# Absolute-value passes with their junk output in the convolution's weight buffer, and a new issue order on four engines

**Profiler page.** How to read it: one execution, slowest core, us unless ns; L and a number is a source line. 1 busy time by engine, 2 the same in 40 slices (tenths; PEclk the granted TensorE clock), 3 DMA queues, 4 the chain that set the end, 5 groups by cost and what they waited for, 6 DMA issues and landing times.

```text
span 208.1 us, 3205 instructions
## 1 busy us (share of the span) xinstructions
PE 187.7 (90%) x1061; PEld 109.9 (53%) x1061; DVE 128.9 (62%) x332; ACT 107.2 (51%) x239; POOL 69.1 (33%) x142
## 2 busy tenths in 40 slices
PE   0999899999999989998788899999999999688873
PEld 0665565554544545533645456735557545475562
DVE  0000266568745897576895678838856856887961
ACT  0000413914557537655129788777766548137852
POOL 1000199857710335300104301325341356306400
PEclk9999999999999999999999999999999999999999
DMA  6999999000000069900000000000000000000001
GB/s 193 426 395 246 393 400 396 19 2 5 0 0 2 0 222 424 403 13 0 0 0 3 2 0 2 0 3 0 0 0 0 3 2 0 0 3 0 0 25 38
DMA packets 5406, 18.82 MB, mean 90 GB/s; under 512 B 816, under 2 KB 2368, under 8 KB 4160
## 3 DMA queue, kind: packets, MB, share of 16 engines
q1 hardware_dynamic: 4432, 17.85, 23.0%
q10 hardware_dynamic: 960, 0.78, 1.3%
HBM read 18.31 MB, written 0.33 MB: 90 GB/s over the span
## 4 chain that ended last, share of the span: by engine, by line
PE 65%; DVE 13%; DMA 8%; ACT 4%; POOL 3%; issue 3%; SPq 1%; DVEq 0%; POOLq 0%; ACTq 0%
PE bank L417 54%; DMA x_sb<-in_xk 8%; PE bank L422 4%; PE bank L456 3%; SPq L378 1%; PE bank L667 1%; DVE stats L1154 1%; DVE prod L1224 1%; ACT pe L769 1%; DVE hmx L1449 1%; DVE prod L1204 1%; DVE sc L1205 1%; PE bank L434 1%; ACT kvb L769 1%; POOL rstd L1055 1%
## 5 line engine op out<-in xcount | busy, mean ns | idle before, releaser
L417 PE MATMUL bank<-tw,lnT 128*128 128x512 f32 x72 | 33.9, 595 | 0.0
L456 PE MATMUL bank<-cw_sb,x_sb 128*64 128x256 f32 (+1 forms) x180 | 22.5, 401 | 5.7 <-DMA x_sb<-in_xk 5.7
L417 PE MATMUL bank<-gu_sb,pe 128*128 128x512 f32 (+1 forms) x80 | 24.8, 499 | 0.6 <-ACT pe L769 0.6
L1154 DVE BATCH_NORM_STATS2 stats<-pe 128x6 f32<-128x256 f32 x18 | 7.4, 412 | 28.3 <-ACT pe L769 28.3
L1055 POOL TENSOR_TENSOR rstd<-veps,nhalf 128x1 f32<-128x1 f32 (+1 forms) x35 | 22.4, 639 | 2.9
L1054 POOL TENSOR_SCALAR veps<-mv 128x1 f32<-128x1 f32 (+1 forms) x35 | 9.5, 272 | 41.4 <-DVE mv L1155 41.2
L417 PE MATMUL bank<-cw_sb,x_sb 128*64 128x256 f32 (+1 forms) x180 | 21.3, 382 | 0.3 <-ACT pe L769 0.3
L783 ACT ACTIVATE lnT<-bank,fc 128x128 f32<-128x128 f32 x36 | 14.4, 456 | 10.8 <-PE bank L422 9.4
L456 PEld LDWEIGHTS bank<-cw_sb,x_sb 128*64 128x64 f32 (+1 forms) x180 | 12.8, 144 | 13.3 <-issue 6.4
L769 ACT ACTIVATE kvb<-bank 128x512 f32<-128x512 f32 (+1 forms) x23 | 13.0, 572 | 10.5 <-PE bank L417 10.5
L417 PEld LDWEIGHTS bank<-tw,lnT 128*128 128x128 f32 x72 | 12.7, 190 | 9.7 <-issue 9.5
(11 more groups left out here) (212 smaller groups left out, 338.1 us busy)
## 6 DMA issues: line engine op xcount, KB each, us to landing
x_sb<-in_xk SPq DMA_DIRECT2D x3, 1152.0 KB, 11.2
gu_sb<-in_moe_gu SPq DMA_DIRECT2D x2, 1024.0 KB, 16.1
x_sb<-in_moe_d SPq DMA_DIRECT2D x1, 1280.0 KB, 7.8
tw<-in_tokw SPq DMA_DIRECT2D x2, 512.0 KB, 20.0
tw<-in_tokw SPq DMA_DIRECT2D x1, 1024.0 KB, 22.5
x_sb<-in_ffg SPq DMA_DIRECT2D x1, 1024.0 KB, 5.1
x_sb<-in_ffu SPq DMA_DIRECT2D x1, 1024.0 KB, 9.8
x_sb<-in_ffd SPq DMA_DIRECT2D x1, 1024.0 KB, 11.8
```

Source lines behind the costliest of these rows:

```text
L417: return te.matmul(o, l, r, start=(c == 0), stop=(c == n - 1))
L456: last = te.matmul(bank[b][v * NB:(v + 1) * NB, cols], xs[0:r, c, v, t, 0, :], cw_sb[0:r, c, :], start=(c == 0 and t % 2 == 0), stop=(c == ...
L1154: link(ve.bn_stats(stats[0:r, i, :], src))
```

**Timings so far.**

| what | before |
|---|---|
| time, median of 3 runs (lowest to highest) | 209.65 us (209.6 to 210.06) |
| the profiled execution: its time, its span | 210.05 us, 208.1 us |
| TensorE busy with matmuls, share of the span | 187.7 us, 90% |
| VectorE, ScalarE, GpSimd busy | 128.9, 107.2, 69.1 us |
| chain of waits, TensorE's share | 65% |
| matmuls of ones | 106 records, 14.7 us |
| TensorE without a matmul in 62.4 to 80, 80 to 100, 100 to 120, 120 to 140 us | 0.8, 1.1, 3.0, 0.6 us |
| first ScalarE pass of `absB` starts | 109.4 us |

**Reference program.**

```python
pe = jax.lax.conv_general_dilated(pixel_values, conv_w, (PS, PS), 'VALID', ...)
...
def _weight_quant(w):
    scale = 1.0 / jnp.clip(jnp.mean(jnp.abs(w)), 1e-05)
    wq = jnp.clip(jnp.round(w * scale), -1.0, 1.0) / scale
    return w + jax.lax.stop_gradient(wq - w)
```

**Patch.** The junk output of `absB` now lies in `cw_sb`, the convolution's weights, in place of `kvb`, and its wait for the second `agg` is gone. The steps of all four engines stand in a new order (the lists of VectorE and GpSimd are left out here). Among the moves: ScalarE has `absB.0` and `absB.1` ahead of `gq.0`, `T.14`, `conv.17` and `aggT.0`, in place of behind `aggT.1`; TensorE has `kv.9`, `kv.10`, `T.13`, `gq.0` and `T.14` ahead of `conv.17`. The statistics of `lo` are a step of their own. There are 51 products of ones in place of 53.

```diff
@@ -60,48 +60,47 @@
...
 TENSOR_ORDER = steps("""
-    cv.0 cv.1 cv.2 cv.3 cv.5 cv.4 cv.6 cv.7 cv.10 cv.8 cv.11 cv.15 cv.12 cv.16 cv.20 cv.17 cv.21 conv.10 cv.22
-    cv.13 cv.9 conv.9 T.0 cv.18 cv.14 cv.23 conv.12 T.1 cv.19 T.2 cv.24 conv.15 T.3 conv.11 sumA.0 kv.0 conv.13
-    T.4 kv.1 conv.14 kv.2 qT.0 T.5 kv.3 q.0 kv.4 T.6 kv.5 T.7 kv.6 T.8 kv.7 T.9 kv.8 T.10 kv.9 clsT.0 conv.16
-    T.11 T.12 conv.17 T.13 gq.0 kv.10 aggT.0 T.14 T.15 proj.0 kv.11 loT.0 kv.12 mod.0 qT.1 kv.13 lnloT.0 q.1
-    kv.14 xT0.0 kv.15 qkv0.0 T.16 qkv0.1 T.17 kv.16 kv.17 yT0.0 ao0.0 xTm.0 gu.0 rt.0 gu.1 aggT.1 proj.1 gu.2
-    loT.1 hT.0 mod.1 lnloT.1 gu.3 hT.1 gs.0 dn.0 xT0.1 qkv0.2 hT.2 qkv0.3 pT.0 gv.0 gu.4 sumB.0 dn.1 hT.3 fold.0
-    dn.2 cls.0 hT.4 dn.3 yT0.1 dn.4 ao0.1 xT0.2 xT1.0 qkv0.4 xTm.1 qkv1.0 gu.5 rt.1 qkv1.1 gu.6 yT0.2 gu.7 hT.5
...
+    cv.0 cv.1 cv.2 cv.3 cv.5 cv.6 cv.4 cv.7 cv.10 cv.8 cv.11 cv.9 cv.15 cv.12 cv.16 cv.13 cv.20 cv.17 cv.21
+    cv.14 cv.18 conv.10 cv.22 cv.19 cv.23 conv.9 T.0 conv.12 sumA.0 T.1 cv.24 conv.11 T.2 kv.0 conv.13 conv.15
+    T.3 conv.14 T.4 kv.1 T.5 kv.2 T.6 qT.0 kv.3 q.0 kv.4 T.7 kv.5 T.8 kv.6 T.9 kv.7 T.10 kv.8 T.11 clsT.0
+    conv.16 T.12 kv.9 T.13 kv.10 gq.0 T.14 conv.17 aggT.0 T.15 proj.0 kv.11 loT.0 kv.12 qT.1 mod.0 kv.13 lnloT.0
+    T.16 kv.14 xT0.0 q.1 qkv0.0 kv.15 qkv0.1 T.17 kv.16 kv.17 yT0.0 ao0.0 xTm.0 gu.0 rt.0 gu.1 aggT.1 proj.1
+    gu.2 loT.1 hT.0 mod.1 lnloT.1 gu.3 gs.0 hT.1 xT0.1 dn.0 qkv0.2 hT.2 qkv0.3 pT.0 gv.0 gu.4 dn.1 fold.0 dn.2
+    sumB.0 hT.3 cls.0 hT.4 dn.3 dn.4 yT0.1 xT0.2 ao0.1 qkv0.4 xT1.0 qkv1.0 xTm.1 gu.5 rt.1 gu.6 qkv1.1 yT0.2
...
 """)
 SCALAR_ORDER = steps("""
...
-    conv.14 qT.0 kv.2 T.5 kv.3 kv.4 T.6 q.0 kv.5 T.7 T.8 kv.6 T.9 kv.7 kv.8 T.10 exp.0 clsT.0 conv.16 T.11 T.12
-    T.13 gq.0 conv.17 aggT.0 kv.9 T.14 kv.10 T.15 loT.0 lon.0 kv.11 kv.12 qT.1 kv.13 n0.0 q.1 lnloT.0 kv.14
-    xT0.0 kv.15 qkv0.0 T.16 qkv0.1 T.17 exp0.0 kv.16 kv.17 yT0.0 exp.1 nm.0 xTm.0 gu.0 rexp.0 aggT.1 absB.0
-    absB.1 gu.1 loT.1 lon.1 hT.0 gu.2 lnloT.1 gu.3 n0.1 hT.1 xT0.1 gexp.0 absB.2 qkv0.2 absB.3 qkv0.3 absB.4
...
+    T.5 kv.2 qT.0 conv.14 T.6 q.0 kv.3 kv.4 T.7 T.8 kv.5 kv.6 T.9 kv.7 T.10 kv.8 T.11 clsT.0 conv.16 exp.0 T.12
+    T.13 absB.0 absB.1 gq.0 T.14 conv.17 aggT.0 kv.9 kv.10 absB.2 T.15 loT.0 kv.11 kv.12 lon.0 qT.1 lnloT.0 n0.0
+    kv.13 xT0.0 q.1 T.16 qkv0.0 kv.14 absB.3 kv.15 qkv0.1 T.17 exp0.0 kv.16 kv.17 yT0.0 absB.4 exp.1 nm.0 xTm.0
+    gu.0 rexp.0 aggT.1 gu.1 loT.1 hT.0 lon.1 lnloT.1 gu.2 n0.1 xT0.1 gexp.0 hT.1 gu.3 qkv0.2 hT.2 qkv0.3 absB.5
...
 WARM = {
-    ("cv", 1): 4, ("xTm", 0): 11, ("xT0", 2): 2, ("xT1", 0): 2, ("xT1", 2): 9, ("yT1", 1): 5, ("yT1", 2): 11,
-    ("fg", 1): 2, ("fT", 2): 7,
+    ("cv", 1): 4, ("xTm", 0): 12, ("xT1", 2): 10, ("yT1", 1): 8, ("yT1", 2): 10, ("xTq", 2): 2, ("fT", 2): 5,
 }
...
         (junk_a,) = views(att[:, :], (3 * KC * C, BF16))
-        (junk_b,) = views(kvb[:, :, :].rearrange("p i n -> p (i n)")[:, T * 3 * P + T * P:], (2 * INNER, BF16))
+        (junk_b,) = views(cw_sb[:, :, :].rearrange("p c n -> p (c n)"), (INNER, BF16))
...
             def abs_b(u):
                 k, half = u // 2, u % 2
-                if u == 0:
-                    ac.wait_ge(agg_ready, 2)
                 ac.wait_ge(ld_ff[k], 16)
                 ac.wait_ge(abs_done, 2 + u)
-                ac.activation(junk_b[:, 0:INNER], ffw_sb[:, k, half * INNER:(half + 1) * INNER], ACT.Abs,
+                ac.activation(junk_b[:, :], ffw_sb[:, k, half * INNER:(half + 1) * INNER], ACT.Abs,
                               accum_out=wsum[:, 2 + u:3 + u]).then_inc(abs_done, 1)
...
             def local_rows(w):
                 b = filled("proj", w)
                 ve.tensor_tensor(lo[:, w, :], bank[b][:, 0:C], red[:, w, :], ALU.add).then_inc(free[b], 1)
+
+            def local_stats(w):
                 read("proj", w)
                 ln_stats(("lo", w), lo[:, w, :])
```

More of the change, by code:

```diff
@@ L68 @@
-    loT.1 hT.0 mod.1 lnloT.1 gu.3 hT.1 gs.0 dn.0 xT0.1 qkv0.2 hT.2 qkv0.3 pT.0 gv.0 gu.4 sumB.0 dn.1 hT.3 fold.0
-    dn.2 cls.0 hT.4 dn.3 yT0.1 dn.4 ao0.1 xT0.2 xT1.0 qkv0.4 xTm.1 qkv1.0 gu.5 rt.1 qkv1.1 gu.6 yT0.2 gu.7 hT.5
-    ao0.2 gu.8 hT.6 gu.9 dn.5 xTm.2 hT.7 dn.6 rt.2 hT.8 dn.7 cgu.0 hT.9 dn.8 yT1.0 dn.9 cT.0 cgu.1 ao1.0 cgu.2
-    cT.1 xT1.1 cgu.3 qkv1.2 cT.2 cgu.4 qkv1.3 cdn.0 xTq.0 cdn.1 cT.3 cdn.2 cT.4 cdn.3 cdn.4 ff.0 cfo.0 xT1.2
-    qkv1.4 yT1.1 ao1.1 ff.1 yT1.2 xTq.1 ao1.2 ff.2 ff.3 fT.0 fT.1 xTq.2 ff.4 ff.5 fd.0 fT.2 fT.3 fd.1 fT.4 fT.5
@@ L73 @@
-    fd.2
+    cv.0 cv.1 cv.2 cv.3 cv.5 cv.6 cv.4 cv.7 cv.10 cv.8 cv.11 cv.9 cv.15 cv.12 cv.16 cv.13 cv.20 cv.17 cv.21
[3 more added lines that the diff above has]
+    T.16 kv.14 xT0.0 q.1 qkv0.0 kv.15 qkv0.1 T.17 kv.16 kv.17 yT0.0 ao0.0 xTm.0 gu.0 rt.0 gu.1 aggT.1 proj.1
@@ new lines @@
+    gu.2 loT.1 hT.0 mod.1 lnloT.1 gu.3 gs.0 hT.1 xT0.1 dn.0 qkv0.2 hT.2 qkv0.3 pT.0 gv.0 gu.4 dn.1 fold.0 dn.2
+    sumB.0 hT.3 cls.0 hT.4 dn.3 dn.4 yT0.1 xT0.2 ao0.1 qkv0.4 xT1.0 qkv1.0 xTm.1 gu.5 rt.1 gu.6 qkv1.1 yT0.2
+    hT.5 gu.7 ao0.2 hT.6 dn.5 gu.8 dn.6 hT.7 xTm.2 gu.9 cgu.0 hT.8 yT1.0 rt.2 dn.7 cgu.1 hT.9 dn.8 dn.9 cgu.2
+    cT.0 ao1.0 cgu.3 cT.1 xT1.1 cgu.4 qkv1.2 cdn.0 qkv1.3 cT.2 cdn.1 cT.3 cdn.2 cT.4 xTq.0 cdn.3 cdn.4 ff.0
+    cfo.0 xT1.2 qkv1.4 yT1.1 ao1.1 ff.1 yT1.2 xTq.1 ao1.2 ff.2 ff.3 fT.0 xTq.2 fT.1 ff.4 ff.5 fd.0 fT.2 fT.3
@@ L74 @@
+    fd.1 fT.4 fT.5 fd.2
 """)
 SCALAR_ORDER = steps("""
-    cp.0 cp.1 cp.2 conv.10 conv.9 T.0 cp.3 T.1 conv.12 abs0.0 T.2 cp.4 conv.15 T.3 conv.11 T.4 conv.13 kv.0 kv.1
-    conv.14 qT.0 kv.2 T.5 kv.3 kv.4 T.6 q.0 kv.5 T.7 T.8 kv.6 T.9 kv.7 kv.8 T.10 exp.0 clsT.0 conv.16 T.11 T.12
-    T.13 gq.0 conv.17 aggT.0 kv.9 T.14 kv.10 T.15 loT.0 lon.0 kv.11 kv.12 qT.1 kv.13 n0.0 q.1 lnloT.0 kv.14
-    xT0.0 kv.15 qkv0.0 T.16 qkv0.1 T.17 exp0.0 kv.16 kv.17 yT0.0 exp.1 nm.0 xTm.0 gu.0 rexp.0 aggT.1 absB.0
@@ L85 @@
-    yT1.2 xTq.1 fgrid.0 fgrid.1 ff.2 ff.3 xq.2 fT.1 xTq.2 fT.0 ff.4 fgrid.2 ff.5 fgrid.3 fT.2 fT.3 fgrid.5 fT.4
-    fT.5
+    cp.0 cp.1 conv.10 abs0.0 cp.2 cp.3 conv.12 T.0 conv.9 cp.4 conv.11 T.1 conv.13 T.2 T.3 T.4 kv.0 kv.1 conv.15
+    T.5 kv.2 qT.0 conv.14 T.6 q.0 kv.3 kv.4 T.7 T.8 kv.5 kv.6 T.9 kv.7 T.10 kv.8 T.11 clsT.0 conv.16 exp.0 T.12
+    T.13 absB.0 absB.1 gq.0 T.14 conv.17 aggT.0 kv.9 kv.10 absB.2 T.15 loT.0 kv.11 kv.12 lon.0 qT.1 lnloT.0 n0.0
+    kv.13 xT0.0 q.1 T.16 qkv0.0 kv.14 absB.3 kv.15 qkv0.1 T.17 exp0.0 kv.16 kv.17 yT0.0 absB.4 exp.1 nm.0 xTm.0
@@ new lines @@
+    gu.0 rexp.0 aggT.1 gu.1 loT.1 hT.0 lon.1 lnloT.1 gu.2 n0.1 xT0.1 gexp.0 hT.1 gu.3 qkv0.2 hT.2 qkv0.3 absB.5
+    exp0.1 gu.4 fold.0 hT.3 tern.0 hT.4 tern.1 n0.2 yT0.1 xT0.2 tern.2 n1.0 xT1.0 qkv0.4 nm.1 xTm.1 qkv1.0
+    exp0.2 tern.3 gu.5 tern.4 rexp.1 qkv1.1 gu.6 hT.5 yT0.2 tern.5 gu.7 hT.6 tern.6 nm.2 exp1.0 gu.8 hT.7 xTm.2
+    gu.9 cgu.0 yT1.0 rexp.2 hT.8 tern.7 hT.9 cgu.1 tern.8 tern.9 cgu.2 cT.0 tern.10 cgu.3 xT1.1 tern.11 qkv1.2
+    cgu.4 cT.1 xq.0 qkv1.3 cT.2 cT.3 cT.4 xTq.0 cev.0 ff.0 exp1.1 xT1.2 qkv1.4 yT1.1 exp1.2 ff.1 xq.1 yT1.2
@@ L87 @@
+    xTq.1 fgrid.0 ff.2 fgrid.1 xq.2 ff.3 xTq.2 fT.1 fT.0 ff.4 fgrid.2 ff.5 fgrid.3 fT.2 fT.3 fgrid.5 fT.4 fT.5
 """)
 VECTOR_ORDER = steps("""
[L89 to L97, removed]
@@ L98 @@
-    fgrid.4 fo.1 fo.2
+    stat.1 stat.0 stat.3 stat.2 stat.10 clst.0 norm.3 norm.1 norm.0 norm.2 stat.4 stat.5 stat.6 stat.9 norm.5
+    cln.0 stat.7 stat.11 sclA.0 stat.12 stat.8 norm.6 norm.4 norm.11 intA.0 qst.0 stat.13 norm.7 norm.10 qn.0
+    lap.0 intA.1 stat.15 norm.9 stat.14 norm.8 norm.12 norm.14 sc.0 norm.13 sc.1 norm.15 sc.2 shift.0 div.0
+    weigh.0 agg.0 stat.17 stat.16 qst.1 lo.0 norm.16 lost.0 qn.1 lap.1 norm.17 tr.0 G.0 sc.3 s0.0 sc.4 s0.1
+    shift0.0 div0.0 v0.0 v0.1 sc.5 shift.1 att0.0 div.1 weigh.1 agg.1 rmax.0 a.0 pick.0 lo.1 lost.1 a.1 tr.1 a.2
@@ L99 @@
+    gshift.0 gdiv.0 a.3 s0.2 s0.3 shift0.1 gval.0 div0.1 v0.2 a.4 sclB.0 clr.0 v0.3 moe.0 att0.1 s0.4 shift0.2
+    div0.2 rmax.1 s1.0 a.5 pick.1 a.6 s1.1 att0.2 a.7 shift1.0 div1.0 a.8 v1.0 v1.1 a.9 rmax.2 ca.0 pick.2 ca.1
+    moe.1 ca.2 n1.1 att1.0 nf.0 ca.3 fx.0 ca.4 s1.2 s1.3 moe.2 shift1.1 n1.2 fa.0 fm.0 div1.1 v1.2 v1.3 s1.4
+    att1.1 shift1.2 div1.2 nf.1 fx.1 fa.1 fm.1 fs.0 att1.2 nf.2 fx.2 fa.2 fm.2 fa.3 fm.3 fs.1 fa.4 fm.4 fo.0
+    fa.5 fm.5 fs.2 fgrid.4 fo.1 fo.2
 """)
 GPSIMD_ORDER = steps("""
-    add.1 tile.0 tile.1 tile.2 add.2 add.3 cls.0 tile.4 tile.10 tile.5 add.10 tile.3 add.4 add.5 add.6 tile.7
@@ L102 @@
-    tile.12 tile.9 add.7 add.8 add.11 tile.11 add.12 q.0 tile.6 tile.8 add.13 tile.13 tile.14 tile.15 add.14
-    add.15 add.16 add.17 tile.16 lo.0 q.1 at0.0 tile.17 moe.0 hid.0 lo.1 hid.1 at0.1 hid.2 hid.3 hid.4 at0.2
-    at1.0 moe.1 cval.0 swap.1 hid.5 hid.6 moe.2 hid.7 hid.8 hid.9 at1.1 ffn.0 swap.2 swap.3 fsc.0 at1.2 swap.4
+    add.1 tile.1 add.2 tile.3 add.3 tile.0 tile.2 add.4 cls.0 add.5 tile.4 add.6 tile.5 tile.6 add.10 tile.7
+    add.11 tile.12 tile.11 add.7 tile.9 add.8 tile.10 add.12 q.0 tile.8 add.13 add.14 tile.15 tile.14 tile.13
@@ L105 @@
```

(6 more changed lines are left out.)

**After the run.** Slower: a run takes 6.2% more time than it did.

The changed kernel takes 222.54 us, the median of 4 runs (221.47 to 224.02), against 209.62 us before (209.51 to 210.06). The ratio is 1.062, with a 95% interval of 1.055 to 1.068: plus 12.9 us. The profiled execution of after is the fastest of its four, with a span of 218.8 us against 208.1 us.

What follows compares the result with a forecast made beforehand. TensorE was taken to bound the kernel, busy 90% of the span. The sum 7.9 + 2 - 0.5 - 1.3 = plus 8.1 us gave 217.7 us, with a range of 213.5 to 220.5 us.

Steps and rivals of the forecast that it cites:

- The direction and this mechanism: Slower, chance 0.92: ScalarE's list puts a wait for the feed-forward load in front of work that TensorE needs.
- a term of 7.9 us: At proj.0: load issued near 76.2, landing near 81.3, so proj.0 starts at 86.0 in place of 78.13 us.
- the new packing of the first convolution steps: Near 21 to 25 us: fuller packing gives back at most the 1 us that TensorE idles there.
- ScalarE's chain from the landing to the copy of `aggT`: After landing near 81.3 us: two 1.24 us passes, then gq.0, T.14, conv.17 (1.6 us); aggT.0 copied near 85.8 us.
- The length of the hole: Ahead of proj.0: TensorE has only a transpose to do for some 8 us.
- a term of 2 us: Behind the hole of 8 us: half rate returns for some microseconds, plus 2 us as an estimate.
- givebacks: Two passes leaving ScalarE's list near 110 us, minus 0.5 us; qkv0.4 filling the hole ahead of xT1.0, minus 1.3 us.
- The tail: Stays bound by the last class tokens and VectorE; its shuffles are worth about nothing.

Runs made afterwards that it cites:

- the six experiments: Six follow-up kernels, four varying the changed kernel's order, one adding products of ones to it, one editing the kernel before: 212.95, 219.18, 208.81, 221.23, 207.29 and 215.26 us.
- the kernel with both edits: Changed kernel with the six absolute-value passes at their old places and att0.0 ahead of shift.1 again: 208.81 us (10 runs), ratio 0.992 to the kernel before.

**Why the direction was right and the size too small.**

**The main cause.** The kernel became slower, 222.54 us in place of 209.62 us, above all because ScalarE works its list in order, and the change put two absolute-value passes, which need the late load of `ffg`, ahead of ScalarE's copy `aggT.0`, which TensorE needed for `proj.0`. TensorE stood 8.46 us. With all six passes back at their old places, and everything else of the change kept, the kernel took 212.95 us in place of 222.54 us: 9.6 of the 12.9 us. The two early passes put alone into the kernel before cost 5.1 us (215.26 against 210.12 us). The direction and this mechanism were predicted. The second cause, which was not, is below: with GpSimd's `shift` out of the way of VectorE's long product as well, the whole loss was gone (208.81 us).

**The load was issued earlier than predicted (a term of 7.9 us, 4.1 us in the trace).** The forecast let the new packing of the first convolution steps gain at most 1 us, so that the load would be issued near 76.2 us and `proj.0` would start 7.9 us late. The trace shows the issue at 73.27 us and `proj.0` 4.08 us late. Of the 3.8 us between them, 2.9 us is the earlier issue. Another 1.0 us is ScalarE's chain from the landing to the copy of `aggT`, 4.5 us in the forecast (its own parts add up to 4.1 us) and 3.5 us in the trace. About 1 us of the early issue is luck of the profiled execution: in the traces of the five other kernels with the new order the load was issued at 73.95 to 74.57 us. With the issue at 74.57 us, in the kernel that has only `att0.0` moved back, `proj.0` started 5.6 us late. The other 2 us is the order. The forecast took the idle time seen near 21 to 25 us for all that the order could give. But with the new order TensorE has four convolution chunks more done when `conv.10` starts (`cv.9`, `cv.13`, `cv.14`, `cv.18`, 24 matmul records, about 2.6 us), and from there to the issue it takes 48.69 us against 49.19 us before, though the products moved ahead of `conv.17` lie in it. The length of the hole was forecast well (some 8 us, measured 8.46 us), but a hole is not a loss: the loss is the hole less what was gained ahead of it.

**The lower clock behind the hole (a term of 2 us).** It was right, though the size was a guess: it was taken from the start of the run, where 26 matmul records and then 52 filled a window of 5.2 us. The granted clock in both of those windows reads 1.00, so they do not show a lower clock by themselves. Behind the hole the granted clock was 0.50 to 0.63, and two products took 2.0 us longer than before. With products of ones in the hole the granted clock stayed at 1.00 and the stretch behind it was 2.0 us shorter.

The Trainium skill, in TensorE: Matmul & The Clock Gate, section "What's actually happening", states that the clock is throttled by default and that activity releases it, with 1.2 and 2.4 GHz as the two levels. The trace agrees: 0.50 in the hole with no matmul in it, 1.00 in the same window with products of ones.

**The step that failed: VectorE's new order had no term in the sum.** The forecast looked at ScalarE's and TensorE's lists, and called only the moves in the tail worth nothing. Two of VectorE's moves cost time. VectorE's step `shift.1` went ahead of `att0.0`, so that its 2.56 us product `weigh.1` ran while GpSimd had to write the tile `shift` for the token norm. That took 2.36 us in place of 0.27 us, TensorE waited 3.22 us in place of 0.91 us, and the clock fell again (`gu.0` took 3.36 us in place of 1.95 us). Between `ao0.0` and `gu.1` this cost 4.2 us in the trace (6.11 to 10.34 us later). With the two steps in their old order the kernel took 219.18 us (218.69 us without its slowest run) in place of 222.54 us, and both 219.18 and 218.69 us lie in the predicted range of 213.5 to 220.5 us. The forecast's plus 8.1 us, less 3.8 us for the first term, plus 4.2 us for this, plus the 1.8 us of givebacks that did not come, plus 0.3 us behind `gu.1`, is 10.6 us; the last product of the trace starts 10.67 us late. The median is 12.9 us late, as the profiled execution is the fastest of the four. So the miss is this step and the givebacks, partly hidden by a first term that was too large.

The Trainium skill, in SBUF — State Buffer, section "SBUF: two separate sides", states that a VectorE operation with two SBUF inputs and a GpSimd operation that reads SBUF exclude each other for a whole instruction. The trace agrees: `weigh.1` reads `kvb` and `sc`, and `shift` ended 0.13 us behind it. The trace of the kernel before had a case in plain view: GpSimd's sum `red` took 2.68 us beside the first such product, and 0.73 us at 75.54 us.

```profile
70.68 2.56 DVE L1224 TENSOR_TENSOR prod<-kvb,sc 128x2304 f32<-128x2304 f32 x1
...
71.15 2.68 POOL L1072 TENSOR_TENSOR red<-pe,red 128x256 f32<-128x256 f32 x1 [13.06 <-ACT pe L769]
```

**The givebacks (0.5 and 1.3 us) did not come.** The passes gone from 110 us and `qkv0.4` in the hole ahead of `xT1.0` were to give 1.8 us. From `gu.1` to `gu.5`, with the same work between them but for four products of ones that are gone, the trace shows 33.0 us before (106.64 to 139.68) and 33.2 us after (116.98 to 150.13). With the six passes put back, the same stretch took 33.2 us, and 33.4 us with `att0.0` put back too, so that their going was worth 0.1 to 0.3 us. The old hole was filled, and new waits stand next to it: `xT0.2` waits 0.74 us for the class rows' norm, and `qkv1.0` and `gu.5` wait 0.56 us each for copies.

**The tail was priced at zero, and lost a little.** `fm.0`, a maximum on VectorE, ahead of `div1.1` made TensorE wait 1.40 us for the attention values, against 0.68 us before, with three more products of ones in the place. With the two holes gone, putting it back took the kernel from 208.81 to 207.29 us, each measured beside other runs of the kernel before (ratios 0.992 and 0.987, with overlapping intervals). By the traces about 0.7 us of that is the order, and 0.8 us a lower clock that one trace shows behind the wait of 1.40 us and the changed kernel's does not. In the changed kernel itself the last stretch came out even (64.5 us before and 64.7 us after, from `gu.5` to the last product).

**What stays open.** The changed kernel's four runs spread over 2.6 us, those of before in the same comparison over 0.6 us. That is no mark of the change: in the next comparison the kernel before spread over 2.5 us (208.85 to 211.32 us, 13 runs, granted clock 0.997 to 1.00). No run tells why. A part lies at the start: in the window of 5.2 to 10.4 us the profiled execution of the changed kernel fits 38 matmul records, the six experiments' traces have 24 to 32 and before 26, so that it lies about 1 us ahead of a usual run at 73 us. The difference between its 221.47 us and the median of 222.54 us may be that; it was not tested. Nor is it shown why the kernel with both edits kept its full clock in four runs of ten: those took 206.68 to 207.63 us, the other six some 2 us more, of which the trace shows 0.8 us.

**What to carry to other kernels.**

- On an engine that works its list in order, place a step that waits for a load by the time at which the load lands, not by when the engine is idle. Find the landing (issue plus latency, here 73.3 + 4.9 us), and ask which steps behind it in the list another engine is waiting for. The freed buffer and the dropped wait made the early place legal, and not good.
- When VectorE's order changes, look at what GpSimd has to do at that moment. A one-column operation on the critical path should not meet a long VectorE product with two SBUF inputs: moving one step by one place was worth 3.9 us here (222.54 against 218.69 us).
- A hole can cost twice, once as idle time and once as lower clock behind it: here 2.0 us behind 8.5 us, 1.4 us behind 4.2 us and 1.7 us behind 3.2 us (`gu.0` and the router's product, 8.65 to 10.34 us late).

**What the runs showed that was not expected.**

- A GpSimd operation on 128x1 elements stands still for nearly the whole of a VectorE product: 2.36 us in place of 0.27 us, the same in three kernels, and each time it ended 0.13 us behind the product.
- It works the other way too. VectorE's sum into `y_sb` took 0.57 us while GpSimd's swap for the next token ran, and 0.29 us when it did not overlap, in the two kernels that differ only by `fm.0`.
- A wait of 3.2 us behind 24 records of ones was enough for the lower clock in `gu.0` (3.36 us in place of 1.95 us); with a wait of 0.7 to 0.9 us at the same place the clock stayed up. Behind a wait of 1.40 us at `yT1.1` it stayed up through the next product in four traces, and fell at once in a fifth (1.93 us in place of 1.10 us).
